# Cross-attention over eight batches: a loop over four of the iterations written out as straight code

## What was changed

`batches` no longer takes an engine and makes no loop: it calls `iteration` with a number for each of the nine iterations. With a number every wait value and every address is a constant. What each iteration computes, its order and its waits are the same.

```diff
-        def batches(eng, iteration):
-
-
-            iteration(0, 0)
-            with eng.Fori(0, (LAST - 2) // 2) as pair:
-                iteration(2 * pair + 1, 1)
-                iteration(2 * pair + 2, 0)
-            for b in (LAST - 2, LAST - 1, LAST, B):
+        def batches(iteration):
+
+
+            for b in range(B + 1):
                 iteration(b, b % 2)
...
-            batches(sp, iteration)
+            batches(iteration)
...
-            batches(pe, iteration)
+            batches(iteration)
...
-            batches(act, iteration)
+            batches(iteration)
...
-            batches(dve, iteration)
+            batches(iteration)
...
-            batches(pool, iteration)
+            batches(iteration)
```

## The computation

```python
q = (queries @ Wq.T + bq).reshape(B, Nq, HEADS, D_K).transpose(0, 2, 1, 3)
k = (keys @ Wk.T + bk).reshape(B, Nk, HEADS, D_K).transpose(0, 2, 1, 3)
v = (values @ Wv.T + bv).reshape(B, Nk, HEADS, D_K).transpose(0, 2, 1, 3)
att = jnp.einsum('bhqd,bhkd->bhqk', q, k) / np.sqrt(D_K).astype(np.float32)
att = jax.nn.softmax(att, axis=-1)
out = jnp.einsum('bhqk,bhkd->bhqd', att, v)
out = out.transpose(0, 2, 1, 3).reshape(B, Nq, HEADS * D_K)
out = out @ Wo.T + bo
out = queries + out
mean = jnp.mean(out, axis=-1, keepdims=True)
var = jnp.var(out, axis=-1, keepdims=True)
out = (out - mean) / jnp.sqrt(var + 1e-05) * gamma + beta
```

## Where the time went without the edit

| | |
|---|---|
| median of 3 runs | 647.87 us (647.38 to 648.42) |
| the profiled execution | 647.85 us, span 645.9 us |
| TensorE matmul (PE) busy | 620.4 us, 96% |
| VectorE (DVE) busy | 476.4 us, 74% |
| GpSimd (POOL) busy | 459.5 us, 71% |
| ScalarE (ACT) busy | 352.0 us, 54% |
| chain of waits that ended last | PE 80%, DVE 10%, POOL 4%, ACT 3%, issue 2% |
| queue of instructions, q8 and q14 | 0.72 and 0.20 MB |

### Its profile

The page is one execution under the profiler, slowest core; times in us unless marked ns, Lnnn a source line. Parts: engine busy times, 40 slices in busy tenths (PEclk is TensorE's granted clock), DMA queues, the critical chain, the costliest instruction groups (busy, mean ns, idle before and its releaser), DMA issues.

```text
span 645.9 us, 14825 instructions
## 1 busy us (share of the span) xinstructions
PE 620.4 (96%) x5217; PEld 423.6 (66%) x5217; DVE 476.4 (74%) x680; ACT 352.0 (54%) x673; POOL 459.5 (71%) x443
## 2 busy tenths in 40 slices
PE   9989999999999998999999999999999999999994
PEld 8756676666766675666766667666667666665542
DVE  4677677777777586766787777866887788765895
ACT  4524566565565465554655645654565666543661
POOL 9401686975978589485888849786787888866852
PEclk9999999999999999999999999999999999999998
DMA  8367532653256513745037632385237531330010
GB/s 303 118 179 163 143 91 69 128 140 76 63 113 147 132 52 86 153 98 152 20 85 169 144 78 53 100 151 136 58 87 161 105 65 44 104 80 20 2 59 28
DMA packets 96021, 67.09 MB, mean 104 GB/s; under 512 B 69892, under 2 KB 82192, under 8 KB 95952
## 3 DMA queue, kind: packets, MB, share of 16 engines
q1 hardware_dynamic: 95952, 66.16, 42.7%
HBM read 24.52 MB, written 3.67 MB: 44 GB/s over the span
## 4 chain that ended last, share of the span: by engine, by line
PE 80%; DVE 10%; POOL 4%; ACT 3%; issue 2%; POOLq 0%; ACTq 0%; DVEq 0%
PE ps_task L599 36%; PE ps_scores L610 11%; PE ps_task L650 10%; PE ps_scoresT L634 9%; PE ps_task L558 6%; DVE top L916 3%; POOL pair_sums L1024 2%; PE ps_task L676 2%; PE ps_scores L599 2%; DVE attn_sums L923 1%; ACT probsT L797 1%; DVE attn_parts L938 1%; POOL head_sums L1032 1%; POOL head_sums L1029 1%; PE ps_scores L578 1%
## 5 line engine op out<-in xcount | busy, mean ns | idle before, releaser
L797 ACT ACTIVATE probsT<-ps_scoresT 125x448 f32<-125x448 f32 x384 | 204.1, 546 | 197.6 <-PE ps_scoresT L634 182.6
L916 DVE TENSOR_REDUCE top<-ps_scores 112x1 f32<-112x750 f32 x256 | 235.7, 928 | 85.7 <-PE ps_scores L610 84.6
L1024 POOL TENSOR_TENSOR pair_sums<-probsT 125x672 f32<-125x672 f32 x122 | 201.3, 1650 | 114.5 <-ACT probsT L797 105.9
L634 PE MATMUL ps_scoresT<-stacks 100*125 100x224 f16 x768 | 134.8, 261 | 1.7 <-ACT probsT L797 1.1
L599 PE MATMUL ps_task<-wvT,ctxT 128*125 128x512 f16 x564 | 134.9, 379 | 0.9 <-DVE parts L873 0.9
L599 PE MATMUL ps_task<-ctxT,wkT 128*128 128x375 f16 x708 | 131.7, 324 | 0.1
L610 PE MATMUL ps_scores<-stacks 96*112 96x512 f16 (+1 forms) x512 | 126.5, 329 | 4.7 <-DVE top L916 2.6
L634 PEld LDWEIGHTS ps_scoresT<-stacks 100*125 100x125 f16 x768 | 93.6, 137 | 40.9 <-ACT probsT L797 6.4
L1029 POOL TENSOR_TENSOR head_sums<-pair_sums 125x224 f32<-125x224 f32 x122 | 89.5, 733 | 10.4
L1032 POOL TENSOR_TENSOR head_sums<-head_sums,pair_sums 125x224 f32<-125x224 f32 x122 | 89.7, 736 | 9.6
L599 PEld LDWEIGHTS ps_task<-wvT,ctxT 128*125 128x125 f16 x564 | 73.3, 136 | 33.7 <-DVE parts L873 1.1
(11 more groups left out here) (100 smaller groups left out, 524.1 us busy)
## 6 DMA issues: line engine op xcount, KB each, us to landing
stacks<-parts SPq DMA_DIRECT2D x256, 60.9 KB, 2.0
ctx_in<-in_ctx SPq DMA_DIRECT2D x8, 768.0 KB, 5.3
stacks<-parts SPq DMA_DIRECT2D x128, 46.9 KB, 2.0
resid<-in_x SPq DMA_DIRECT2D x8, 448.0 KB, 3.9
ctx_in<-in_ctx SPq DMA_DIRECT2D x7, 512.0 KB
out_y<-y SPq DMA_DIRECT2D x16, 224.0 KB, 2.3
x_in<-in_x SPq DMA_DIRECT2D x8, 256.0 KB, 3.0
stacks<-parts SPq DMA_DIRECT2D x128, 14.0 KB, 1.8
```

Of the source, the lines that this page charges most:

```text
L634: last = nc.tensor.matmul(ps_scoresT[0:KP, piece % 2, NQ * i:NQ * i + NQ], stacks[:, g, h, KP * k:KP * k + KP], stacks[:, g, h, Qc], start ...
L797: nc.scalar.activation(probsT[0:KP, g % 2, h, 2 * j:2 * j + 2, :].rearrange("p k q -> p (k q)"), ps_scoresT[0:KP, piece % 2, 0:2 * NQ], AC ...
L916: nc.vector.tensor_reduce(top[0:QP, g % 2, HG * q + h:HG * q + h + 1], ps_scores[0:QP, s % RING, 0:NK], AX.X, ALU.max).then_inc(top_ready, 1)
L1024: nc.gpsimd.tensor_tensor(pair_sums[0:KP], probsT[0:KP, g % 2, h, 0:3, :], probsT[0:KP, g % 2, h, 3:6, :], ALU.add).then_inc(pair_sums_rea ...
```

## Forecast, written ahead of the run

The prediction took TensorE to bound the kernel; removing its jump back saves 2.13 + 0.95 + 0.75 = 3.83 us, taking 647.87 us to 644.0 us, with a range of 643.0 to 645.5 us.

## Measured

Run time stayed within half a per cent, down by 0.48%.

The straight kernel takes 644.14 us (median of 6 runs, 643.83 to 645.4), the kernel before 647.73 us in the same series (6 runs, 647.15 to 648.42). The ratio is 0.9952, 95% interval 0.9941 to 0.9964: 3.6 us less, clear of noise. The profiled execution took 644.03 us and has a span of 642.0 us, 3.9 us less than that of before.

A forecast was written before the change was run, and what follows sets the result against it.

The forecast's parts named there:

- The pause of 2.13 us and the slow stretch of 1.70 us both go, 3.83 us in all: TensorE's jump back between iterations 2 and 3: without it the 2.13 us pause and 0.95 + 0.75 us of low clock go.
- The slow stretch is always paid: Behind the jump's pause: clock 0.72, then 0.78 of full, over 3.4 us each, counted as 0.95 and 0.75 us lost.
- All of it lies on the path that sets the end: At the jump: all 3.83 us count toward the end, since TensorE is full before and behind it.
- No other engine's time counts as long as TensorE has work: Around the loop's exit: TensorE is busy 76.53 and 76.17 us of 77, so the other engines' time does not count.
- Straight code runs no slower than rolled code, and the registers' going brings at most some tenths: Loop body: no loss from straight code; register arithmetic is at most some tenths of the idle 0.47 us in 77 us.
- The total: Whole kernel: from 647.87 us to 644.0 us, 0.6% less; chance of faster by over 0.2% is 0.90.
- The way to the other side, straight code whose fetch comes late twice, 651.7 us: Straight part: two late fetches with slow stretches cost 7.7 us against 3.8 us won; slower by over 0.2%: chance 0.04.

The follow-up runs named there:

- the second series: The kernel before, unchanged, run again beside the first three experiments (jump announced; only TensorE loops; all but TensorE loop): 647.41 us, median of 25 runs.

## Looking back

### Why the prediction was right, and where only its total was

I forecast 644.0 us from 647.87 us, in a range of 643.0 to 645.5 us; measured are 644.14 us.

The main cause is TensorE's jump back between iterations 2 and 3. In the rolled kernel, where TensorE repeats iterations 1 and 2 as 3 and 4, those two take 76.90 and 76.20 us, against 74.57 us for rolled iterations without it: 3.96 us. Of these 2.33 us fall into iteration 2, which holds the pause of 2.13 us, and 1.63 us into iteration 3, which holds 3.4 us at half clock. With the loop put back on TensorE alone the pause is back (2.31 us) and the kernel takes 649.05 us; with TensorE alone straight and all others looped it takes 643.53 us.

- *The pause of 2.13 us and the slow stretch of 1.70 us both go, 3.83 us in all.* Right in kind and size, 3.96 us measured. Behind the pause the granted clock was 0.50 for 3.4 us, which windows with other bounds show as 0.72 and 0.78; in straight code it is 1.00 there. The low clock came with the pause and not with the loop: with the jump announced ahead, the pause moved to the loop's exit (1.96 us), and the stretch at 0.50 moved with it.
- *The slow stretch is always paid.* The sum took this for granted, and the runs speak against it. In the second series the kernel before ran 25 times: the six shortest took 644.94 to 645.80 us, all at a mean granted clock of 0.997, the others 646.84 to 648.35 us, 17 of those 19 at 0.993 to 0.995. One stretch of 3.4 us at half clock is 0.0026 of 646 us. So in six of the 25 the kernel before most likely paid no such stretch; straight code gains 3.6 us by the medians of the first series and little over 1 us against those. No trace of one is on record, so what became of the pause in them is not shown. The kernels with TensorE straight had a low clock once each too, 0.993 at 645.4 us (of six) and 645.49 us (of ten).
- *All of it lies on the path that sets the end.* Right: the two iterations grew by 3.96 us, and the pause and the half clock account for 2.13 + 1.7 = 3.83 us of them.
- *No other engine's time counts as long as TensorE has work.* Not so: with only TensorE straight the others' jumps cost it 0.94 us, which in the kernel before lay under TensorE's own pause, and GpSimd's form of code sets 0.36 us of each iteration, as the next step tells.
- *Straight code runs no slower than rolled code, and the registers' going brings at most some tenths.* Wrong, and the row that says so was in front of me. TensorE was busy for 76.53 us of 77 in a stretch that is mostly rolled and 76.17 us in a straight one, and I read the 0.36 us as nothing. It is the price of every straight iteration: 74.92 us for 74.57, four times, 1.43 us given back. What takes it away is GpSimd's loop: with it alone rolled, all four iterations take 74.57 us and the one execution took 642.13 us, the least of all. With every engine but TensorE rolled, three of the four take 74.57 us, and the median of ten runs, 643.53 us, is below the 644.14 us of the straight kernel in spite of the 0.94 us. With GpSimd's register form, its `pair_sums` is held up (2.30 us for 1.61) and VectorE's `attn_parts` passes in 0.44 us; in straight code VectorE's is held up (1.47 us), and TensorE, which needs VectorE's next result sooner than GpSimd's, waits for 0.82 us in place of 0.47.
- *The total.* By the loop alone it would have been 3.96 - 1.43 = 2.5 us. The profiled spans differ by 3.9 us because two stretches in which no line changed were shorter too: 0.78 us ahead of iteration 1, and 0.53 us behind iteration 7. So the cause and its size were right, and that the total came within 0.2 us was luck: the 1.43 us left out and the 1.3 us of the two other stretches nearly cancel.
- *The way to the other side, straight code whose fetch comes late twice, 651.7 us.* It did not happen: no "issue" wait of TensorE's matmuls is left in the straight kernel.

Of the two stretches one has a pattern. Behind iteration 7 the three kernels with TensorE in the loop took 27.10 to 27.33 us and the four without 26.51 to 26.60. In the kernel before, the load of the last residual (the input that is added back to the output) is issued 6.41 us behind the start of that stretch, in the one after 8.14 us; GpSimd's sum with it then begins at 10.1 or 12.0 us, and the sooner one overlaps VectorE's `attn_sums`, which takes 1.43 us for 0.39. Why the load goes out sooner was not tried. Ahead of iteration 1 the seven traces lie between 103.32 and 104.28 us, and the first transposes of tokens begin at 6.61 to 7.67 us; with one trace for each kernel that cannot be told from chance, and stays open.

### What to carry to other kernels

A jump back in an engine that is full can cost more than its pause: here 2.3 us around the pause and, in most executions, 1.6 us by the lower clock on TensorE, and nothing more by the jumps of the four others at the same time. Look for an "issue" gap at a loop's ends, and try the loop written out on that one engine alone; with two trips, announcing the jump only moved the pause to the exit. When two stretches that should be alike differ by a few tenths of a microsecond in TensorE's busy time, find the wait behind it before calling it nothing: here it came once per iteration.

### What the runs showed of the hardware that I had not expected

- Announcing a jump that is then not taken cost nearly as much as not announcing one that is: 3.75 us at the exit against 3.96 us at the jump.
- The low clock came 1.5, 1.2 and 0.4 us behind the end of the pause in the three traces that have one of about 2 us on TensorE; by the mean clocks not every execution seems to have had it.
- Rolling up GpSimd's code alone made four iterations 0.36 us shorter each (642.13 us in one execution, against 644.14 us for all straight), through which of two overlapping instructions of VectorE and GpSimd is held up: 1.04 us on VectorE or 0.69 us on GpSimd. VectorE's register form alone cost 0.09 us per iteration.
- Two iterations more of written-out code did not move more instruction bytes: 0.67 MB straight, 0.72 MB rolled.
